# One-hots of the last sweep: two of six odd-tile comparisons go from VectorE to GpSimd

### Which function is being tuned?

```python
def _L3_gnn_ref(node_features, edge_attr_e3nn, node_attr_scalar_raw, W_msg_tp, W_msg_lin, W_upd_tp, W_upd_lin, edge_index):
    row = edge_index[0]
    col = edge_index[1]
    x_j = node_features[col]
    m = jnp.einsum('ei,ej,ijh->eh', x_j, edge_attr_e3nn, W_msg_tp) * norm_msg_tp
    m = jax.nn.silu(m)
    m = m @ W_msg_lin * norm_lin
    agg = jax.ops.segment_sum(m, row, num_segments=n_nodes)
    u = jnp.einsum('ni,nh,ihk->nk', node_features, agg, W_upd_tp) * norm_upd_tp
    u = jax.nn.silu(u)
    u = u @ W_upd_lin * norm_lin
    return node_features + u
```

### What does the change do?

In every group of the last sweep VectorE compares the first four odd tiles and GpSimd the last two, after its split of the odd half. GpSimd waits for the same release of the buffer as VectorE, and TensorE waits for one semaphore more before it adds an odd half. Apart from that, ScalarE's early request of the square-root table in the sweep before writes a column of its own per group, and no longer waits for the request before it.

```diff
+POOL_ODD = 2
...
-        warm = sb("warm", [P, 1])
+        warm = sb("warm", [P, NG + 1])
...
+        s_hotpool = sem("src_block_one_hot_of_last_tiles_ready")
...
+            def last_odd(g):
+
+                s, n = g % 2, SUB[1][1] - SUB[1][0]
+                if later(g):
+                    pool.wait_ge(s_used3, 2 * g - 2)
+                for k in range(n - POOL_ODD, n):
+                    last = nc.gpsimd.tensor_scalar(hot_odd[s][:, k * BLK8:(k + 1) * BLK8], count_c[:, :],
+                                                   src_blk8[:, g * G + SUB[1][0] + k:g * G + SUB[1][0] + k + 1], None,
+                                                   ALU.is_equal)
+                last.then_inc(s_hotpool, 1)
+
             for g in range(NG):
                 split(2 * g, 0)
                 split(2 * g + 1, 1)
+                last_odd(g)
...
-                if not_first(n):
-                    act.wait_ge(s_warm, n)
-                nc.scalar.activation(warm[:, :], part[:, 0:1], ACT.Sqrt).then_inc(s_warm, 1)
+                nc.scalar.activation(warm[:, bass.ds(n, 1)], part[:, 0:1], ACT.Sqrt)
...
-                        for k in range(n):
+                        for k in range(n - POOL_ODD):
...
                     pe.wait_ge(s_hoteven if h == 0 else s_hotodd, i + 1)
+                    if h == 1:
+                        pe.wait_ge(s_hotpool, i + 1)
                     pe.wait_ge(s_spread, q + 1)
```

More of the change, by code:

```diff
@@ L395, in build @@
         s_sq = sem("message_squares_ready")
-        s_warm = sem("square_root_table_asked")
         s_evac = {ph: sem(f"group_sums_added_{ph}") for ph in ("l1a", "l1b", "l2")}
```

### What did one profiled run look like?

How to read it: one execution, slowest core, us unless ns; L and a number is a source line. 1 busy time by engine, 2 the same in 40 slices (tenths; PEclk the granted TensorE clock), 3 DMA queues, 4 the chain that set the end, 5 groups by cost and what they waited for, 6 DMA issues and landing times.

```text
span 2950.3 us, 79296 instructions
## 1 busy us (share of the span) xinstructions
PE 2534.6 (86%) x26124; PEld 2146.8 (73%) x26125; DVE 2269.5 (77%) x5453; ACT 1832.7 (62%) x3966; POOL 1531.3 (52%) x1710
## 2 busy tenths in 40 slices
PE   0759999997899999997567889998885799999995
PEld 0649999995688888886227889888884566666662
DVE  8876666664777777773658898998994899999994
ACT  0026777772355555550246888888882799999990
POOL 0017777771666666660006777777771244444440
PEclk9979999998899999998898999999996899999998
DMA  4013211111211111110592111111212122222220
GB/s 164 0 26 81 52 36 36 38 34 40 48 48 45 46 37 33 31 31 13 224 412 50 34 36 37 37 37 37 35 31 89 64 93 92 92 93 93 92 75 4
DMA packets 126910, 191.45 MB, mean 65 GB/s; under 512 B 44660, under 2 KB 103500, under 8 KB 123128
## 3 DMA queue, kind: packets, MB, share of 16 engines
q1 hardware_dynamic: 85176, 176.32, 18.0%
q0 software_dynamic: 41664, 14.30, 4.4%
HBM read 141.04 MB, written 49.47 MB: 65 GB/s over the span
## 4 chain that ended last, share of the span: by engine, by line
DVE 35%; PE 26%; issue 17%; POOL 8%; DMA 7%; DVEq 4%; ACT 2%; ACTq 0%; SPq 0%; POOLq 0%
PE acc L1707 14%; POOL rows L689 8%; DVE edge_keys L1578 7%; PE acc L1687 7%; DVE big L1599 4%; DMA rows<-x_table,gather_row 4%; DVE rows L1136 3%; DMA t_table<-big 3%; DVE big L1617 2%; DVE big L1148 2%; DVE big L1101 1%; DVE moving L1187 1%; PE acc L1889 1%; PE acc L1865 1%; DVE big L1057 1%
## 5 line engine op out<-in xcount | busy, mean ns | idle before, releaser
L1707 PE MATMUL acc<-big 128*128 128x144 bf16 (+1 forms) x10044 | 890.1, 251 | 119.8 <-DVE big L1061 83.9
L1707 PEld LDWEIGHTS acc<-big 128*128 128x128 bf16 x10044 | 776.4, 101 | 213.1 <-issue 89.3
L751 ACT ACTIVATE node_work<-count,edge_keys 128x128 bf16<-128x128 f32 x2418 | 725.7, 387 | 35.4 <-PE acc L1687 15.6
L689 POOL DMA_INDIRECT rows<-t_table,gather_row x496 | 499.2, 1006 | 191.8 <-issue 134.3
L1687 PE MATMUL acc<-select,hot_lane 128*128 128x32 f32 (+2 forms) x4836 | 570.9, 277 | 23.3 <-DVE select L1270 22.9
L1687 PEld LDWEIGHTS acc<-select,hot_lane 128*128 128x128 f32 x4836 | 560.1, 193 | 30.2 <-issue 28.4
L757 ACT ACTIVATE hot_lane<-node_work 128x1664 f32<-128x1664 bf16 x186 | 296.0, 1592 | 423.4 <-PE acc L1687 421.2
L689 POOL DMA_INDIRECT rows<-h_table,src_node x434 | 411.6, 948 | 246.6 <-issue 115.0
L689 POOL DMA_INDIRECT rows<-x_table,gather_row x372 | 359.3, 966 | 270.6 <-DMA x_table<-xc 156.9
L1687 PE MATMUL acc<-big,edge_keys 128*128 128x400 bf16 x2418 | 430.6, 333 | 21.7 <-DVE edge_keys L1578 21.6
L1101 DVE TENSOR_TENSOR big<-acc,hot_window 128x432 f32<-128x432 f32 (+2 forms) x496 | 295.0, 603 | 170.0 <-PE acc L1707 159.2
(11 more groups left out here) (340 smaller groups left out, 3094.5 us busy)
## 6 DMA issues: line engine op xcount, KB each, us to landing
t_table<-big SPq DMA_DIRECT2D x25, 1840.0 KB, 6.5
hot_lane<-near_rows SPq DMA_DIRECT2D x62, 416.0 KB, 3.4
hot_lane<-window_rows SPq DMA_DIRECT2D x62, 416.0 KB, 3.5
big<-lane_rows SPq DMA_DIRECT2D x62, 224.0 KB, 3.2
big<-lane_rows SPq DMA_DIRECT2D x62, 192.0 KB, 3.1
big<-lane_rows SPq DMA_DIRECT2D x62, 160.0 KB
big<-rel_rows SPq DMA_DIRECT2D x62, 160.0 KB
rows<-t_table,gather_row POOLq DMA_INDIRECT x496
```

What stands on the lines that cost most here:

```text
L689: nc.gpsimd.indirect_dma_start(out=rows[:, s, k, 0:dim], out_offset=None, in_=table, in_offset=bass.IndirectOffsetOnAxis(ap=row[:, t:t + 1 ...
L751: last = nc.scalar.activation(lane_far[:, k * P:(k + 1) * P], count[:, 0:P], ACT.Abs, scale=-1.0, bias=dst_key[:, bass.ds(g * G + k, 1)])
L1707: last = M.matmul(to[:, k - k0, :], hot_T[ph][s][c][:, k * P:(k + 1) * P], x_part[ph][i][:, c * XW[ph]:(c + 1) * XW[ph]], start=(c == 0 an ...
```

### How fast was the old version?

| | |
|---|---|
| median of 3 runs | 2951.82 us (2951.32 to 2952.32) |
| profiled execution's own time | 2952.11 us |
| its span | 2950.3 us |
| PE busy, share of the span | 2534.6 us, 86% |
| DVE (VectorE) busy | 2269.5 us, 77% |
| ACT (ScalarE) busy | 1832.7 us, 62% |
| POOL (GpSimd) busy | 1531.3 us, 52% |
| mean granted TensorE clock | 0.947 of full speed |

### Faster or slower?

Run time stayed within half a per cent, down by 0.43%.

The changed kernel takes 2938.31 us (median of 5 runs, 2936.99 to 2940.68) against 2951.82 us (now also 5 runs, 2949.16 to 2953.23): a ratio of 0.9957, interval 0.9944 to 0.9970, or 13.5 us less. The profiled span fell from 2950.3 to 2935.9 us.

A forecast was written before the change was run, and what follows sets the result against it. It took VectorE to bound the last sweep: 30.6 us freed there, but at most 18 us won before TensorE sets the pace (2934 us), then a little loss from engines hindering each other gave 2937 us, range 2930 to 2956.

The forecast's parts named there:

- the 30.6 us that it gave VectorE back: Last sweep: moving two of six comparisons off VectorE returns 0.49 us a group, 30.6 us over 62 groups.
- What VectorE gets back, 0.49 us a group: Last sweep: two comparisons at 0.247 us each leave VectorE, saving it 0.49 us a group.
- TensorE's limit of 8.93 us a group: Last sweep: once its wait for the spread message is gone, TensorE sets the pace at about 8.93 us a group.
- the ceiling of 18 us: Last sweep: the most to be won is 62 x 0.29 = 18 us, giving 2934 us.
- the one wait that the view of waits listed: Last sweep: TensorE waits for the spread message 12.4 us in 43 groups, 0.29 us each.
- GpSimd has room: Last sweep: GpSimd, waiting 207.4 us for ScalarE, can take two comparisons, 2 to 3 us a group beside its 4.1 us.
- The two engines hinder each other only a little, 3 us in all: Last sweep: GpSimd and VectorE slow each other, a little loss that moves the forecast from 2934 to 2937 us.
- the first 0.2 us a group: Last sweep: VectorE can pay 0.2 us a group for GpSimd's interference before TensorE waits again.
- The two subtractions that it compared for this, of 367 and 1837 ns: Evidence of interference: GpSimd's subtraction takes 367 ns, but 1837 ns when it meets VectorE's bf16 products.
- the next split starts later, but its result is wanted some microseconds after: GpSimd in the last sweep: the added comparisons delay its next split, whose result is wanted only some microseconds after.
- The other way round, 2990 us if VectorE is held for a whole comparison a group: Last sweep: GpSimd holds up VectorE's bf16 work 1.1 us, net 0.6 us a group, giving 2990 us; slower had chance 0.18.

### Why the prediction came out right, and which steps of it missed

It forecast 2937 us, in a range of 2930 to 2956, and faster as the likeliest outcome; the kernel takes 2938.31 us. Two of its terms were wrong and offset each other. Of the 30.6 us that it gave VectorE back, it let 12.6 us be lost to a limit of TensorE that was not there, and 3 us to GpSimd and VectorE hindering each other, which cost 14 us. It had no price for the second, so that the two nearly cancelled is luck.

**The main cause.** VectorE paces the last sweep, before and after. The change took 0.47 us of comparisons a group from it (six in 1.48 us, then four in 1.01 us), and GpSimd's work gave back 0.23 us, so a group of the sweep went from 9.23 to 8.99 us, 62 times: 15 us by this one group, 13.9 us by the length of the whole sweep in the traces (564.6 to 550.7 us), 13.5 us by the medians. Two runs bracket it. With GpSimd's comparisons made once ahead of the sweep and VectorE still making only four a group, the kernel took 2923.07 us. With GpSimd's comparisons added and all six left on VectorE it took 2967.78 us, 14.6 us more than the kernel before beside it.

**What VectorE gets back, 0.49 us a group: right.** It measured 0.47 us.

**TensorE's limit of 8.93 us a group, and with it the ceiling of 18 us: wrong.** The prediction took the period less the one wait that the view of waits listed as TensorE's least time. With GpSimd's comparisons out of the sweep the group took 8.76 us with TensorE doing all its work, and the kernel gained 28 us. In the changed kernel TensorE was not the limit either: with the additions of one tile of every even half left out, about 0.5 us a group, the kernel took 2938.36 us, the same as with them. A TensorE busy share of 194 in 200 us was not a floor; the same work fitted at a period 5% shorter.

**GpSimd has room: right, at a higher price than bounded.** The bound was 1.1 to 1.5 us for one comparison. It took 1.28 us with VectorE nearly idle and 1.65 us on average in the sweep, 3.29 us a group against a bound of 3. Nobody waited for its result in the steady sweep.

**The two engines hinder each other only a little, 3 us in all: wrong in size.** It cost VectorE 0.23 us a group, about 14 us. The prediction held the first 0.2 us a group to be free, because TensorE would set the pace, and counted only what came on top; no part of it was free. It also looked for the cost in VectorE's bf16 products of 768 elements, and these did lose time beside GpSimd: three of them took 1.50 us with GpSimd idle. But they had lost it before the change too, beside the split of the even message (1.77 us), and lost hardly more beside a comparison (1.80 us). (The two subtractions that it compared for this, of 367 and 1837 ns, are different instructions; the second writes f32.)

The larger part of the loss lay in a place that the prediction had passed over with "the next split starts later, but its result is wanted some microseconds after". That is true of the result. But the later split meets another instruction: its last subtraction fell on VectorE's one-hot of the source's low three bits for the odd half (48 elements), which took 352 in place of 192 ns. With that subtraction left out this low one-hot was back at 192 ns, the group 0.15 us shorter, and the kernel took 2931.76 us; the sweep took 542.4 us in place of 550.7. The next 0.05 us is the one-hot for the next group's near end (1664 elements), 643 to 690 ns, beside the comparisons, and 0.02 us are the products.

By the Trainium skill, "SBUF — State Buffer", section "SBUF: two separate sides", a GpSimd instruction that reads SBUF and a VectorE instruction with two SBUF inputs hold a shared pair of ports in turn, each for its whole length. By that rule the low one-hot, which has two such inputs, should stand until the subtraction ends, and the trace agrees: the one ends at 2605.86 us, the other 0.06 us later. For the comparisons the measurements decide against the rule as stated. The second comparison of a group (1.28 us alone) and the three products of 768 elements (1.50 us alone) would need 2.78 us in turn, but both were done within 2.17 us (from 2602.62 to 2604.79 us).

**The other way round, 2990 us if VectorE is held for a whole comparison a group: it did not happen.** The comparisons gave way more than VectorE did: of the two in one group the first took 1.31 and the second 1.99 us, against 1.28 us alone.

**What was not isolated.** The change also let ScalarE ask for the square-root table in the sweep before without waiting for the request before it. That was in all the changed kernels and in no run by itself. The last sweep began at 2315.3 us before the change and between 2313.1 and 2317.5 us in the kernels that had it, so no share of it can be told from the scatter. Of the 14.4 us by which the profiled span fell, 13.9 lie within the last sweep.

### What carries over to other kernels?

When work moves to an idle engine, ask not only whether its results come in time but what else on that engine is pushed along, and onto which instructions of the busy engine it then falls: here a 0.4 us subtraction, started about 1 us later within its group, cost VectorE 0.16 of the 0.23 us a group, while the 3.3 us of new work mostly took a place beside VectorE's products where the split had cost nearly as much. A busy engine's period less its listed wait is no lower bound; cut a little of its work and see whether the time moves. And a forecast that lands within 0.1% can rest on two wrong terms, which only runs that take each away can show.

### What did the runs show of the hardware?

Of four GpSimd comparisons of 400 bf16 elements against a scalar, made ahead of the sweep with VectorE nearly idle, three took 1276 to 1277 ns and the first, which began while VectorE's one-hot of 1664 elements ran, 1630 ns. In the sweep they took 1645 ns on average, against 0.25 us apiece for VectorE's in a row. GpSimd and VectorE slow each other unevenly: VectorE's one-hot of 1664 elements took 690 in place of 643 ns beside the comparisons, and three bf16 products of 768 elements 1.80 us, against 1.77 us beside the even split and 1.50 us with GpSimd idle. The even split, moved away from these products, got faster (its parts 611, 487 and 588 ns before, 477, 276 and 396 ns after). In proportion VectorE lost most where two small instructions with f32 inputs met, 160 ns on one of 192.
